# One gram product per sample on a quarter of TensorE's array, with ScalarE sharing the repacks

## The diff under test

Each sample gets its own product of 39 by 39 columns. The first sample of a pair writes PSUM partitions 0 to 38, the second 64 to 102; with the two halves h on partitions 0 to 63 and 64 to 127 of embT, four products in a row use four different quarters of the array. A gram stage has 128 products instead of 64, in 3 batches per half instead of 6, and each batch is copied as 103 partitions by 39 columns for each pair. The gram tiles of all four tiles lie in the shared buffer. The repack of s = 1 is issued by ScalarE, directly behind its gram copies, for tiles 0 and 1 (before: GpSimd for tile 0, SyncE for tile 1); GpSimd keeps that of tile 3 and SyncE that of tile 2. The last two turns of tile 3 move from between the parts of layer 1 of tile 2 to behind it. The warm-up products write the wide_ps banks.

```diff
--- before.py
+++ after.py
@@ -9,11 +9,12 @@
 TILES = BATCH // TILE
 PAIRS = TILE // 2
 HALF = TILE // 2
-GW = 2 * FIELDS
 HALF_PAIRS = PAIRS // 2
-BATCH_PAIRS = [6, 6, 5, 5, 5, 5]
+COLUMN_TILE = 64
+GRAM_ROWS = COLUMN_TILE + FIELDS
+BATCH_PAIRS = [11, 11, 10]
 GRAM_BATCHES = len(BATCH_PAIRS)
-assert sum(BATCH_PAIRS) == HALF_PAIRS and max(BATCH_PAIRS) * GW <= 512
+assert sum(BATCH_PAIRS) == HALF_PAIRS and max(BATCH_PAIRS) * FIELDS <= 512
 DENSE = 16
 H1, H2 = 512, 256
 M1, M2 = H1 // 128, H2 // 128
@@ -104,7 +105,7 @@
 STEPS = (hots(0, 5) + turns(0, 0) + hots(6, 8) + turns(0, 1) + hots(9, 10) + turns(0, 2) + hots(11, 13) + turns(1, 0)
          + hots(14, 16) + turns(1, 1) + hots(17, 17) + turns(1, 2) + hots(18, 20) + turns(2, 0)
          + [("gram", 0), ("gram", 1)] + turns(2, 1, 2) + [("gram", 2)] + layer1_of(0) + layer1_of(1) + turns(3, 0)
-         + [("l1", 2, 0), ("l1", 2, 1)] + turns(3, 1) + [("l1", 2, 2)] + turns(3, 2) + [("l1", 2, 3)]
+         + layer1_of(2) + turns(3, 1, 2)
          + [("gram", 3), ("l2", 0), ("l1", 3, 0), ("l1", 3, 1), ("l3", 0), ("l1", 3, 2), ("l1", 3, 3), ("l2", 1), ("l3", 1)])
 TURNS = [step[1:] for step in STEPS if step[0] == "turn"]
 assert sorted(TURNS) == [(u, k) for u in range(TILES) for k in range(GROUPS)]
@@ -170,8 +171,8 @@
 
 
         PARTS_WORDS, IDS_WORDS = RING * KC_MAX * PARTS_W, LOT_RING * LOT_MAX * BATCH
-        GRAM_WORDS = GW * PAIRS
-        shared = sb("shared", [128, max(PARTS_WORDS + IDS_WORDS, 2 * GRAM_WORDS)])
+        GRAM_WORDS = FIELDS * PAIRS
+        shared = sb("shared", [128, max(PARTS_WORDS + IDS_WORDS, TILES * GRAM_WORDS)])
         zT = sb("zT", [128, TILES, 2, CHUNKS, PAIRS])
         w1_sb = sb("w1_sb", [128, CHUNKS, H1])
         w2_sb = sb("w2_sb", [128, M1, H2])
@@ -189,9 +190,8 @@
 
         hot_words = sb("hot_words", [128, AHEAD * KC_MAX * BATCH // 2])
         hot = hot_words[0:TP, :].bitcast(bf16).rearrange("p (i k b) -> p i k b", i=AHEAD, k=KC_MAX)
-        gram_words = [shared[0:GW, GRAM_WORDS * t:GRAM_WORDS * (t + 1)] for t in range(2)]
-        gram_words += [hot_words[0:GW, 0:GRAM_WORDS], sb("last_gram", [GW, GRAM_WORDS])[:, :]]
-        grams = [words.rearrange("p (n j) -> p n j", n=GW) for words in gram_words]
+        grams = [shared[0:GRAM_ROWS, GRAM_WORDS * t:GRAM_WORDS * (t + 1)].rearrange("p (n j) -> p n j", n=FIELDS)
+                 for t in range(TILES)]
 
 
         parts_words = shared[0:TP, 0:PARTS_WORDS]
@@ -245,7 +245,7 @@
         gram_done = [sem("gram_done_a"), sem("gram_done_b")]
         gram_out = [sem("gram_out_a"), sem("gram_out_b")]
         repacked = [sem(f"repacked{t}") for t in range(TILES)]
-        repacked_by_pool = {t: sem(f"repacked_by_pool{t}") for t in (0, TILES - 1)}
+        repacked_by_pool = sem("repacked_by_pool")
         l1_done = sem("l1_done")
         h1_out = sem("h1_out")
         l2_done = sem("l2_done")
@@ -261,7 +261,7 @@
             for h in range(2):
                 eng.wait_ge(gram_out[h], GRAM_BATCHES * (t + 1))
             for at, rows, g0, n in blocks:
-                src = grams[t][FIELDS * s:FIELDS * s + rows, FIELDS * s + g0:FIELDS * s + g0 + n, :]
+                src = grams[t][COLUMN_TILE * s:COLUMN_TILE * s + rows, g0:g0 + n, :]
                 eng.dma_start(zT[at:at + rows, t, s, 0:n, :].rearrange("r c j -> r (c j)"),
                               src.rearrange("r c j -> r (c j)")).then_inc(done, 16)
 
@@ -320,7 +320,7 @@
             load_layers(sp)
             for t in range(TILES - 1):
                 repack(sp, t, 0, BLOCKS, repacked[t])
-                if t not in repacked_by_pool:
+                if t == TILES - 2:
                     repack(sp, t, 1, BLOCKS, repacked[t])
             repack(sp, TILES - 1, 0, BLOCKS[:LATE_BLOCKS], repacked[TILES - 1])
             sp.wait_ge(y_out, len(HEADS))
@@ -343,9 +343,7 @@
                             out=emb[:, DIM * row:DIM * (row + 1)], out_offset=None, in_=tables[ORDER[GROUP_AT[k] + i]],
                             in_offset=bass.IndirectOffsetOnAxis(ap=idx[:, at:at + 1], axis=0),
                         ).then_inc(gathered[t][k], 16)
-                if t == 2:
-                    repack(pool, 0, 1, BLOCKS, repacked_by_pool[0])
-            repack(pool, TILES - 1, 1, BLOCKS, repacked_by_pool[TILES - 1])
+            repack(pool, TILES - 1, 1, BLOCKS, repacked_by_pool)
 
         def take_turned(copy, eng, t, k, e, done):
 
@@ -363,7 +361,7 @@
             for q in range(GRAM_BATCHES):
                 pr = batch_pairs(q)
                 eng.wait_ge(gram_done[h], GRAM_BATCHES * t + q + 1)
-                src = gram_bank(GRAM_BATCHES * t + q, h)[0:GW, 0:GW * len(pr)].rearrange("r (j n) -> r n j", n=GW)
+                src = gram_bank(GRAM_BATCHES * t + q, h)[0:GRAM_ROWS, 0:FIELDS * len(pr)].rearrange("r (j n) -> r n j", n=FIELDS)
                 at = HALF_PAIRS * h + pr[0]
                 copy(grams[t][:, :, at:at + len(pr)], src).then_inc(gram_out[h], 1)
 
@@ -476,6 +474,8 @@
                         take_turned(copy, act, t, k, 1, turn_out[0])
                 elif step[0] == "gram":
                     take_grams(copy, act, step[1], 0)
+                    if step[1] < TILES - 2:
+                        repack(act, step[1], 1, BLOCKS, repacked[step[1]])
                     if step[1] == TILES - 1:
                         repack(act, TILES - 1, 0, BLOCKS[LATE_BLOCKS:], repacked[TILES - 1])
                 elif step[0] == "l1":
@@ -538,9 +538,12 @@
                         pe.wait_ge(h1_out, M1 * t)
                     for c, j in enumerate(batch_pairs(q)):
                         for h in range(2):
-                            pair = embT[DIM * h:DIM * h + DIM, t, GW * j:GW * (j + 1)]
-                            ins = nc.tensor.matmul(gram_bank(n, h)[0:GW, GW * c:GW * (c + 1)], pair, pair,
-                                                   start=True, stop=True)
+                            for s in range(2):
+                                at = FIELDS * (2 * j + s)
+                                sample = embT[DIM * h:DIM * h + DIM, t, at:at + FIELDS]
+                                ins = nc.tensor.matmul(gram_bank(n, h)[COLUMN_TILE * s:COLUMN_TILE * s + FIELDS,
+                                                                       FIELDS * c:FIELDS * (c + 1)], sample, sample,
+                                                       start=True, stop=True)
                             if j == batch_pairs(q)[-1]:
                                 ins.then_inc(gram_done[h], 1)
 
@@ -550,9 +553,9 @@
                     pe.wait_ge(w1_in, 16 * CHUNKS)
                     pe.wait_ge(dense_in, 16 * (DENSE_CHUNKS + 2))
                 if m == 0:
-                    if t in repacked_by_pool:
+                    if t == TILES - 1:
                         pe.wait_ge(repacked[t], 16 * REPACKS)
-                        pe.wait_ge(repacked_by_pool[t], 16 * REPACKS)
+                        pe.wait_ge(repacked_by_pool, 16 * REPACKS)
                     else:
                         pe.wait_ge(repacked[t], 16 * 2 * REPACKS)
                 if t == 0 or t == TILES - 1:
@@ -589,8 +592,8 @@
 
             pe.wait_ge(warm_zeros, 1)
             zero_words = h1[:, 0, :].bitcast(bf16)
-            for _ in range(WARM_PRODUCTS):
-                nc.tensor.matmul(gram_ps[0][:, 0:512], zero_words[:, 0:128], zero_words[:, 512:1024], start=True, stop=True)
+            for i in range(WARM_PRODUCTS):
+                nc.tensor.matmul(wide_ps[i % 2][:, :], zero_words[:, 0:128], zero_words[:, 512:1024], start=True, stop=True)
             for step in STEPS:
                 if step[0] == "hot":
                     look_up(step[1])
```

## The program it belongs to

```python
def reference(dense_ctx, ids, tbl_0, ..., tbl_38, W_top1, b_top1, W_top2, b_top2, W_top3):
    e = jnp.stack([tbl_0[ids[:, 0]], ..., tbl_38[ids[:, 38]]], axis=1)   # (512, 39, 64) f32
    gram = jnp.einsum('bfd,bgd->bfg', e, e)
    row, col = jnp.triu_indices(39, k=1)
    z = gram[:, row, col]                                                # (512, 741)
    h = jnp.concatenate([z, dense_ctx], axis=1)                          # (512, 757)
    h = jnp.maximum(h @ W_top1 + b_top1, 0.0)                            # 512 wide
    h = jnp.maximum(h @ W_top2 + b_top2, 0.0)                            # 256 wide
    return h @ W_top3                                                    # (512, 1)
```

## The kernel as it stood

| | before |
|---|---|
| median of 3 runs | 135.81 us (135.56 to 138.26) |
| the profiled execution | 135.44 us, its span 133.6 us |
| TensorE products busy | 126.9 us (95%), 1944 records |
| VectorE, ScalarE, GpSimd busy | 80.5, 69.2, 83.6 us |
| granted TensorE clock | full (1.0) over the span |
| gram products (L542) | 352 + 160 records, 13.9 + 7.0 us busy |

### Its profile

One profiled execution on the slowest core, in us unless ns is written; L12 is line 12 of the kernel. 1 busy time (PEld: TensorE's weight loads), 2 busy tenths in 40 slices (PEclk: granted clock), 3 DMA queues, 4 the chain that ended last, 5 costly groups with the idle time before them and its releaser, 6 DMA issues.

```text
span 133.6 us, 4524 instructions
## 1 busy us (share of the span) xinstructions
PE 126.9 (95%) x1944; PEld 115.1 (86%) x1944; DVE 80.5 (60%) x173; ACT 69.2 (52%) x131; POOL 83.6 (63%) x90
## 2 busy tenths in 40 slices
PE   5999999999999999999999999589999999997993
PEld 2379999898999989989998998579999999757691
DVE  1799999999999999999600778580000245500000
ACT  4269387667959548458123777471222456412222
POOL 1677777778778888887777789778778500270000
PEclk9999999999999999999999999999999999999999
DMA  3898787857868683759945115233332100050000
GB/s 122 278 335 242 230 237 213 262 102 263 246 181 276 174 263 66 199 125 334 332 60 167 29 34 139 71 79 76 88 74 56 28 1 5 0 134 5 0 0 1
DMA packets 11890, 18.46 MB, mean 138 GB/s; under 512 B 3986, under 2 KB 5560, under 8 KB 11870
## 3 DMA queue, kind: packets, MB, share of 16 engines
q1 hardware_dynamic: 8866, 15.00, 35.8%
q0 software_dynamic: 2688, 2.81, 10.7%
q10 hardware_dynamic: 316, 0.36, 0.9%
HBM read 16.37 MB, written 0.00 MB: 123 GB/s over the span
## 4 chain that ended last, share of the span: by engine, by line
PE 90%; ACT 2%; DMA 2%; SPq 2%; issue 1%; DVE 1%
PE gram_ps L503 46%; PE wide_ps L563 19%; PE gram_ps L542 10%; PE gram_ps L593 5%; PE wide_ps L542 4%; PE turn_ps L522 3%; DMA zT<-last_gram 2%; SPq L265 2%; ACT embT L414 2%; PE gram_ps L577 1%; PE turn_ps L585 1%; DVE last_gram L368 0%; ACT hot_words L414 0%; DVE h L402 0%; ACT h L448 0%
## 5 line engine op out<-in xcount | busy, mean ns | idle before, releaser
L342 POOL DMA_INDIRECT emb<-tbl,idx x72 | 76.9, 1068 | 24.9 <-issue 21.6
L503 PE MATMUL gram_ps<-hot_words,shared 125*64 125x256 bf16 x1116 | 62.3, 273 | 0.0
L503 PEld LDWEIGHTS gram_ps<-hot_words,shared 125*64 125x64 bf16 x1116 | 60.4, 110 | 1.3 <-issue 0.7
L396 DVE TENSOR_SCALAR hot_words<-chunk_of 125x1024 bf16<-125x1024 f16 x93 | 34.6, 433 | 0.1
L433 ACT ACTIVATE chunk_of<-shared,first_row 125x512 f16<-125x512 int32 x41 | 26.8, 712 | 7.9 <-DMA shared<-ids_hot 7.7
L563 PEld LDWEIGHTS wide_ps<-zT,w_sb 128*128 128x128 f32 x224 | 25.5, 192 | 2.7 <-issue 1.5
L563 PE MATMUL wide_ps<-zT,w_sb 128*128 128x128 f32 x224 | 26.2, 276 | 1.4 <-ACT hot_words L414 0.7
L358 DVE COPY embT<-turn_ps 64x256 f32<-64x256 f32 (+1 forms) x12 | 4.5, 379 | 24.5 <-PE turn_ps L522 24.3
L414 ACT ACTIVATE embT<-turn_ps 64x256 f32<-64x256 f32 (+1 forms) x36 | 13.5, 375 | 9.0 <-PE turn_ps L522 8.4
L383 DVE TENSOR_TENSOR shared<-shared 125x512 f32<-125x512 f32 (+1 forms) x21 | 15.5, 736 | 2.7 <-DMA shared<-tbl 2.6
L441 ACT ACTIVATE h<-wide_ps,b_sb 128x128 f32<-128x128 f32 x16 | 5.9, 367 | 19.4 <-PE wide_ps L563 19.4
(11 more groups left out here) (28 smaller groups left out, 48.9 us busy)
## 6 DMA issues: line engine op xcount, KB each, us to landing
shared<-ids_hot SPq DMA_DIRECT2D x9, 512.0 KB, 5.1
shared<-tbl SPq DMA_DIRECT2D x12, 224.0 KB
shared<-tbl SPq DMA_DIRECT2D x9, 280.0 KB
w_sb<-w SPq DMA_DIRECT2D x7, 256.0 KB
emb<-tbl,idx POOLq DMA_INDIRECT x72, 2.5
shared<-ids_hot SPq DMA_DIRECT2D x2, 256.0 KB
w_sb<-w SPq DMA_DIRECT2D x1, 512.0 KB
shared<-tbl SPq DMA_DIRECT2D x12, 26.0 KB
```

The source lines that it names most:

```text
L342: pool.indirect_dma_start(out=emb[:, DIM * row:DIM * (row + 1)], out_offset=None, in_=tables[ORDER[GROUP_AT[k] + i]], in_offset=bass.Indir ...
L396: ins = nc.vector.tensor_scalar(hot[:, s % AHEAD, k:kc:kc // 2, :], chunk_of[:, s % AHEAD, :, :], float(k), None, ALU.is_equal)
L503: ins = nc.tensor.matmul(gram_ps[g % 2][DIM * h:DIM * h + DIM, at:at + 256].rearrange("d (t b) -> d t b", t=TILES), upper[:, i, a, k, :, 1 ...
```

## Measured

Change in run time: +9.3%.

The changed kernel takes 150.66 us (148.86 to 152.63, 4 runs) against 136.66 us (135.56 to 138.26) of the kernel before: a ratio of 1.093, 95% interval 1.073 to 1.114. By the medians it is slower by 14 us. Medians, here and in the experiments, are of all runs and ratios of the fast runs alone, since some executions of a kernel fall into a slower state; by the fast runs this change costs 12.7 us. The predicted 141 us and the range up to 147 were too low.

The account below looks back on a forecast made before the run. The prediction took TensorE to bound the stretch and summed 135.8 + 4 (late layer 1 of tile 0) + 1 (clock) + 0.4 (tile 3) to about 141 us, range 135 to 147.

Parts of the forecast that it names:

- If four really overlap and issue keeps up, some 10 to 14 ns each: Gram stages: 256 records a tile at 10 to 14 ns each make a stage 2.5 to 3.6 us, 1 to 2 less.
- no row shows so short an interval: Gram stages: caveat that no profile row showed records as close as the assumed 10 to 14 ns.
- Six issues of ScalarE between copies, 4 to 7 us, nothing behind them moves: ScalarE, tiles 0 and 1: six repacks cost 4 to 7 us; layer 1 of tile 0 starts 4 us late.
- TensorE stands idle about 9 us, which may also lower its clock; 1 us for that: TensorE ahead of layer 1 of tile 0: about 9 us idle may lower its clock, adding 1 us.
- Tile 3, "+0.4": Tile 3: gram stage saves 1.3 us, but copies of the last two turns show; about +0.4 us.
- The bad side: Slow case for the gram products: at 20 ns each the kernel takes 147 us.

## Review

### Why the prediction was wrong

The main cause: cutting each pair product into one product per sample doubled the instructions of the gram stages, and TensorE ran out of them. One 16 KB transfer brings 256 instructions, which are 128 records of products (a 32-bit product is two records) with their weight loads; at the 10 to 15 ns from record to record that were measured they are used up in 1.3 to 1.9 us, while in the starved stages the transfers followed each other every 3.4 to 5.1 us. With the products changed and nothing else the kernel took 146.98 us against 135.97, with three idle stretches of 1.59, 2.07 and 1.79 us in the gram stages of tiles 0 and 1, each ending 1.5 to 1.6 us after such a transfer landed. That it is the instructions and not the array was shown three ways: with each product twice as wide the kernel got faster (143.92 us) and the stretches shorter (3.22 instead of 5.45 us); with only 144 of 256 records a tile kept it took 133.15 us, and the first stretch came after about the same number of records (214 and 216) but in another tile; and with narrow products two at a time, without the quarters, stretches of 0.34, 0.85 and 1.38 us came as well.

It is not the only cause. The other part of the change, ScalarE issuing repacks, made the kernel before take 149.17 us instead of 135.97 when it alone was added, so either part is enough for nearly the whole loss. In the changed kernel itself, layer 1 of tile 0 starts 12.0 us late: 6.3 us of that arise in the gram stages of tiles 0 and 1, where TensorE lacks instructions, 4.5 us between them and the stage of tile 2, where ScalarE issues, 0.9 in that stage and 0.3 ahead of it all.

Point by point, for layer 1's start, where the prediction gave a time for each step:

| step | predicted, us | in the changed kernel, us |
|---|---|---|
| gram products of tile 0 (gram 0) copied | 77 | 79.7 |
| ScalarE's first six issues done | 82.5 | 85.2 |
| gram 1 copied | 84 | 89.8 |
| second six done | 89.5 | 94.5 |
| turns (transposed rows) of tile 2 copied | 91 | 96.0 |
| gram 2 copied | 94.7 | 102.2 |

- "If four really overlap and issue keeps up, some 10 to 14 ns each": the overlap is real, 9.8 ns from record to record over 151 records of tile 3 and 14.4 over the first 216. That issue keeps up is the step that failed. A stage was to take 2.5 to 3.6 us; the one at tile 3, which no other engine held up, takes 4.77, of them 1.80 idle. The prediction noted that no row shows so short an interval, and then priced only the array. The profile before had a sign of it: 15 instruction transfers of 16 KB over the span, and those beside gram 0 to 2 began at 77.1, 81.6 and 88.6 us, for 128 records each; no two were closer than 4.5 us.
- Six issues of ScalarE between copies, 4 to 7 us, nothing behind them moves: right in kind and size, 5.31 and 4.62 us. In the changed kernel only the second set is on the path, since gram 1 was starved of instructions beside the first. The cost alone was larger than predicted: with only these repacks moved to ScalarE the kernel took 149.17 us, 13.2 more, because there both sets stopped TensorE (4.42 and 6.22 us) and its clock fell behind each. With only these repacks taken from ScalarE again, the changed kernel took 148.65 us: 1 to 2 us less, which is not clear of noise.
- "TensorE stands idle about 9 us, which may also lower its clock; 1 us for that": the mechanism is right, the term too small. In the changed kernel the granted clock is 0.5 from 80.2 to 90.5 and from 93.9 to 100.7 us. With the products alone it is 0.5 from 80.7 to 104.6; 112 records of layer 1 took 15.13 instead of 12.74 us by it, and gram 2 took 8.9 instead of 5.3, though not by the clock alone. Nor is idling all that lowers it: with the pair products issued in two halves of 39 streamed columns (161.75 us) it was 0.5 from 95.5 to 115.9 us, though TensorE had all its instructions.
- Tile 3, "+0.4": a saving of 1.3 us was counted for the gram stage, and none came (4.77 against 4.71 us). The two turns moved right before this stage cost what was said: 2.15 us from the end of layer 1's part to the gram stage, where it was 0 after the last part before, less the 0.56 us of turns that moved out of layer 1: 1.6 us.
- Sum: the span grew by 13.4 us: 12.0 to the start of layer 1 as told above, 1.6 for the turns, 0.2 less behind. The prediction had 4 for the first (its own steps give 4.5: 94.7 against 90.19), plus 1 for the clock.
- The bad side was put at 147 us, for 20 ns a record. It assumed a slower but even pace, without stops and without a fall of the clock.

### What to carry to other kernels

When a change cuts products into smaller ones, count the instructions of the stretch against the instruction transfers in the profile: here 256 instructions per transfer and one transfer per 3.4 to 5.1 us, so no less than some 27 to 40 ns (an estimate from these two numbers) for each record with its weight load, whatever the array could do; bursts under that pace are free only as far as the instructions already fetched reach (216 records in gram 0 here, about 150 in gram 3). Idle time put down to "issue" on TensorE in the middle of a run of products, with a 16 KB instruction transfer landing 1.2 to 1.6 us before it ends, was this here. Do not put a run of transfer issues on an engine whose next copy TensorE waits for: six cost 4.6 to 5.4 us here, in line with everything behind them, and the half clock came on top.

### What the hardware showed that was not expected

- More work per instruction made the kernel faster: doubling the streamed columns of every gram product took it from 146.98 to 143.92 us.
- A starved TensorE gets its instructions in a slow cycle. With the products alone changed it went on at 78.35, 82.43 and 86.70 us; the next transfer began 1.1 to 1.4 us later each time (79.7, 83.6, 87.8), took 1.0 to 1.5 us, and in the two cases where TensorE was out of instructions again it went on 1.5 to 1.6 us after the landing. No two of these transfers overlapped.
- Time from the start of one record to the next at full clock, with 64 rows of the array in use: 35 ns with 78 columns of weights and either 78 or 39 streamed, two at a time; 19 ns with 39 and 39, two at a time; 17 ns with 39 and 78, four at a time; 10 to 15 ns with 39 and 39, four at a time. Halving the streamed side alone gave nothing, and the kernel with it took 161.75 us; halving the weights as well took 35 to 19 ns.
- The Trainium skill ("TensorEngine Tiling (Array Packing)", Instruction Overhead) says that "A matmul with free_dim=1 has same latency as free_dim=60". By such a floor 78 streamed columns would take 1.3 times as long as 39. At tile 3, four at a time, it was 17.1 against 9.8 ns, 1.7 times, so this floor does not show there. The 35 ns that did not move show one on the weights' side, which the sentence does not cover. Why the weights' side costs that was not tried.
- Taking a cost off the path did not give its time back: without ScalarE's issues TensorE started gram 2 5.9 us earlier (90.24 against 96.10) but on the half clock, which held until 105.5 us, and layer 1 of tile 0 began only 2.4 us earlier (99.97 against 102.37) and ran 2.6 us longer.
